# A two-layer graph network on eight cores: layer 0's first operands in five loads instead of nine

### Which function is being tuned?

```
for l in range(2):
    m_left, m_right = h @ W_left[l].T, h @ W_right[l].T
    u_left, u_right = h @ m_left.T / sqrt(384), h @ m_right.T / sqrt(384)
    u = u_left * triu(adj) + u_right * triu(adj, 1).T
    e = exp(u) * adj
    h_lin = h @ W_lin[l].T + b_lin[l]
    h = relu(layer_norm(e / (sum(e) + 1e-10) @ h_lin, ln_a[l], ln_b[l]))
return layernorm(x + h)          # x: 64 graphs x 128 nodes x 384 features, float32
```

### Which lines change?

Chunk 0 of the left weights and of x is loaded as before, each by itself. Chunks 1 and 2 of the left weights come in one load, as do those of x, and the right weights, three loads before, come in one. The semaphores follow: the rounding of chunk 1 or 2 waits for the joint load. The left weights' and x's chunks are 192 KB and 256 KB each.

```diff
--- before.py
+++ after.py
@@ -200,9 +200,10 @@
         def place(key):
             return (tile + c_bank)[TILE_BANK[key]]
 
-        x0_landed = [sem(f"x0_landed{c}") for c in range(HC)]
+        x0_landed = [sem(f"x0_landed{number}") for number in range(2)]
         x1_landed = sem("x1_landed")
-        w0_landed = [[sem(f"w0_landed{k}{c}") for c in range(HC)] for k in (LEFT, RIGHT)]
+        left_w0_landed = [sem(f"left_w0_landed{number}") for number in range(2)]
+        right_w0_landed = sem("right_w0_landed")
         lin0_landed = sem("lin0_landed")
         w1_landed = [sem(f"w1_landed{k}") for k in range(KINDS)]
         bias_landed = sem("bias_landed")
@@ -297,11 +298,12 @@
 
         @block.sync
         def _(sp):
-            for c in range(HC):
-                sp.dma_start(raw_w[0][LEFT][:, c], w_feat[0, LEFT, :, c]).then_inc(w0_landed[LEFT][c], DMA)
-                sp.dma_start(x_in[0][:, c], x_feat[0, :, c]).then_inc(x0_landed[c], DMA)
-            for c in range(HC):
-                sp.dma_start(raw_w[0][RIGHT][:, c], w_feat[0, RIGHT, :, c]).then_inc(w0_landed[RIGHT][c], DMA)
+
+            for number, chunks in enumerate((slice(0, 1), slice(1, HC))):
+                sp.dma_start(raw_w[0][LEFT][:, chunks], w_feat[0, LEFT, :, chunks])\
+                  .then_inc(left_w0_landed[number], DMA)
+                sp.dma_start(x_in[0][:, chunks], x_feat[0, :, chunks]).then_inc(x0_landed[number], DMA)
+            sp.dma_start(raw_w[0][RIGHT], w_feat[0, RIGHT]).then_inc(right_w0_landed, DMA)
             sp.dma_start(raw_w[0][LIN], w_feat[0, LIN]).then_inc(lin0_landed, DMA)
             sp.dma_start(bias[:], b_lin.partition_broadcast(P)).then_inc(bias_landed, DMA)
             sp.dma_start(triangles[:], triangles_in).then_inc(triangles_landed, DMA)
@@ -564,7 +566,7 @@
         @block.scalar
         def _(act):
             def first_weights_high(kind, c):
-                act.wait_ge(w0_landed[kind][c], DMA)
+                act.wait_ge(left_w0_landed[min(c, 1)] if kind == LEFT else right_w0_landed, DMA)
                 nc.scalar.activation(w_hi[:, 0, kind, c], raw_w[0][kind][:, c], ACT.Copy)\
                   .then_inc(w0_hi_done, 1)
 
@@ -778,7 +780,7 @@
         @block.vector
         def _(dve):
             def first_x_high(c):
-                dve.wait_ge(x0_landed[c], DMA)
+                dve.wait_ge(x0_landed[min(c, 1)], DMA)
                 nc.vector.tensor_copy(ht_hi[0][:, c], x_in[0][:, c]).then_inc(x0_hi_done, 1)
 
             def first_x_low(c):
```

### What does the profiler show before the change?

How to read it: one execution, slowest core, us unless ns; L and a number is a source line. 1 busy time by engine, 2 the same in 40 slices (tenths; PEclk the granted TensorE clock), 3 DMA queues, 4 the chain that set the end, 5 groups by cost and what they waited for, 6 DMA issues and landing times.

```text
span 121.4 us, 1785 instructions; the slowest of 8 cores (120.2 to 121.4 us)
## 1 busy us (share of the span) xinstructions
PE 108.4 (89%) x638; PEld 99.9 (82%) x638; DVE 88.2 (73%) x228; ACT 64.1 (53%) x132; POOL 10.3 (8%) x25
## 2 busy tenths in 40 slices
PE   5099999999999999999999999999999999999100
PEld 4087888999888889999888889999999999998000
DVE  0198269827989879798878553378698979997971
ACT  4135363224673739575733366273863246699940
POOL 3000000000002020000002200000022000422330
PEclk9999999999999999999999999999999999999965
DMA  3899999967000000002910000000000000003153
GB/s 86 208 286 334 311 350 291 254 152 88 1 0 3 0 0 5 0 0 61 399 61 0 5 0 0 0 0 0 5 0 0 0 3 5 0 8 122 53 207 130
DMA packets 4184, 10.40 MB, mean 86 GB/s; under 512 B 592, under 2 KB 2128, under 8 KB 4176
## 3 DMA queue, kind: packets, MB, share of 16 engines
q1 hardware_dynamic: 4176, 10.29, 28.0%
HBM read 8.72 MB, written 1.57 MB: 85 GB/s over the span
## 4 chain that ended last, share of the span: by engine, by line
PE 87%; DMA 4%; DVE 3%; issue 1%; POOL 1%; ACT 0%; POOLq 0%; SPq 0%; DVEq 0%
PE tile L335 17%; PE tile L336 17%; PE tile L337 17%; PE tile L357 7%; PE u_bank L335 5%; PE u_bank L337 5%; PE u_bank L336 5%; DMA x_in<-x_feat_dram 4%; PE c_bank L467 2%; PE c_bank L461 2%; PE c_bank L464 2%; PE tile L478 2%; PE c_bank L336 2%; PE c_bank L335 2%; PE c_bank L337 2%
## 5 line engine op out<-in xcount | busy, mean ns | idle before, releaser
L336 PE MATMUL tile<-ht_lo,w_hi 128*128 128x512 f32 (+1 forms) x72 | 24.3, 337 | 0.0
L335 PE MATMUL tile<-ht_hi,w_hi 128*128 128x512 f32 (+1 forms) x72 | 24.2, 336 | 0.0
L337 PE MATMUL tile<-ht_hi,w_lo 128*128 128x512 f32 (+1 forms) x72 | 24.2, 336 | 0.0
L335 PE MATMUL tile<-w_hi,ht_hi 128*128 128x384 f32 x48 | 16.4, 343 | 0.0
L337 PE MATMUL tile<-w_hi,ht_lo 128*128 128x384 f32 x48 | 16.1, 335 | 0.0
L336 PE MATMUL tile<-w_lo,ht_hi 128*128 128x384 f32 x48 | 16.1, 335 | 0.0
L337 PEld LDWEIGHTS tile<-ht_hi,w_lo 128*128 128x128 f32 x72 | 13.6, 189 | 1.5
L335 PEld LDWEIGHTS tile<-ht_hi,w_hi 128*128 128x128 f32 x72 | 13.6, 189 | 1.2
L336 PEld LDWEIGHTS tile<-ht_lo,w_hi 128*128 128x128 f32 x72 | 13.6, 189 | 1.2
L599 ACT ACTIVATE m_hi<-tile 128x512 fp32r<-128x512 f32 x15 | 8.7, 596 | 10.0 <-PE tile L337 7.8
L335 PE MATMUL u_bank<-m_hi,ht_hi 128*128 128x256 f32 x48 | 13.8, 288 | 0.0
(11 more groups left out here) (100 smaller groups left out, 219.9 us busy)
## 6 DMA issues: line engine op xcount, KB each, us to landing
residual<-x_tok_dram SPq DMA_DIRECT2D x2, 768.0 KB, 6.2
z<-w_feat_dram SPq DMA_DIRECT2D x6, 192.0 KB, 6.1
residual<-w_feat_dram SPq DMA_DIRECT2D x2, 576.0 KB, 14.8
out_dram<-residual SPq DMA_DIRECT2D x3, 384.0 KB, 2.4
adj<-adj_pair_dram SPq DMA_DIRECT2D x2, 512.0 KB, 10.4
x_in<-x_feat_dram SPq DMA_DIRECT2D x3, 256.0 KB, 5.2
x_in<-x_feat_dram SPq DMA_DIRECT2D x1, 768.0 KB, 10.4
hlin<-w_feat_dram SPq DMA_DIRECT2D x1, 576.0 KB, 7.8
```

What stands on the lines that cost most here:

```text
L335: nc.tensor.matmul(dst, lhs_hi, rhs_hi, start=first, stop=False)
L336: nc.tensor.matmul(dst, lhs_hi, rhs_lo, start=False, stop=False)
L337: return nc.tensor.matmul(dst, lhs_lo, rhs_hi, start=False, stop=last)
```

### How long did it take before?

| | us |
|---|---|
| time, median of 2 runs | 123.33 (123.2 to 123.46) |
| the profiled execution's own time | 123.24 |
| its span, slowest core (all cores) | 121.4 (120.2 to 121.4) |
| TensorE matmul busy in the span | 108.4 (89%) |
| VectorE busy | 88.2 (73%) |
| ScalarE busy | 64.1 (53%) |
| chain that ended last: TensorE / DMA / VectorE | 87% / 4% / 3% |

### What was predicted before the run?

The prediction took loading (the first x chunk's landing), then TensorE, as the bound where the change acts. It summed 0.0 for chunk 0, +0.2 us for x chunk 1 and 0.0 for the rest to 123.5 us, range 122.8 to 124.4 us.

### Did it help?

Change in run time: +1.5%.

The changed kernel is slower: its time over that of the kernel before is 1.015 (95% interval 1.0101 to 1.0199), about 1.9 us. The profiled execution took 125.29 us, with a span of 123.5 us on the slowest core, where the kernel before had 123.24 and 121.4 us. The ratio leaves out executions in which the cores of a die ran at a lower clock, and any more than 1.5% above the fastest of their kernel; three of the changed kernel's (126.37, 126.40 and 126.63 us) are out for the second reason alone, so the change is, if anything, worse than 1.5%.

A forecast was written before the change was run, and what follows sets the result against it.

The forecast's parts named there:

- The landing of the joint load: Layer 0's first projection: x chunks 1 and 2, loaded together, are both in near 9.2 us, an estimate.
- TensorE wants chunk 1 at 9.58 us: First projection: x chunk 1 rounded at about 9.65 us, TensorE loading its weights at 9.58 us; 0.1 to 0.3 us wait.
- the sum: Whole kernel: 0.0 for chunk 0, +0.2 us for x chunk 1, 0.0 for the rest, giving 123.5 us.
- The right weights, whole: Before the right projections: they land near 11 us, VectorE has until 14 us; any wait is small.
- Fewer issues give nothing: Load issue at the start: four SyncE issues fall away, but SyncE was ahead of the transfers; no gain on the path.
- An earlier first x chunk, 0.5 us and a faster kernel, from the longer rows of the joined loads: Kernel start, strongest opposing case: longer rows crowd x chunk 0 less, landing it 0.5 us earlier; kernel ends at 122.8 us.

### Why was the prediction wrong?

The prediction was 123.5 us with at most 0.3 us of new wait; the kernel was slower by 1.5% (1.0101 to 1.0199), about 1.9 us. Half of its mechanism was right: x chunk 1 arrives late when it is joined to chunk 2, and TensorE runs dry behind chunk 0. The size of that wait was wrong, and the larger term, the clock behind the wait, was missing.

The main cause: x's chunk 1, loaded jointly with chunk 2, comes after TensorE has finished chunk 0 on seven of the eight cores, and on some of them the idle time puts off the rise of TensorE's clock. With x alone loaded apart again the changed kernel was within noise of the kernel before (1.0016, 0.9987 to 1.0044); with x alone joined, in the kernel before, it was slower by 1.1% (1.0047 to 1.0175). Most of the price is not the wait but the clock behind it: with the wait left in place and six matmuls of zeros run in it, the changed kernel fell from 1.018 (1.014 to 1.022) to 1.0049 (1.0027 to 1.0072) on the same chip. Of 2.2 us, 1.6 us came back; the 0.6 us that stay are the wait and what the fillers cost, and no run parts the two.

**The landing of the joint load: right at the median, not on the core that counts.** It was put near 9.2 us; VectorE took it up at 8.90 to 10.10 us, median 9.4 us over the eight cores, and the 10.10 us are those of the slowest core.

**"TensorE wants chunk 1 at 9.58 us", so at most 0.3 us of wait: the step that failed first.** That was read on the slowest core of the kernel before, and on this core chunk 0 had landed last: TensorE started it at 6.00 us, the seven others at 4.79 to 5.25 us. Those were through chunk 0 about 0.8 us sooner and had so much less slack. After the change cores were idle for up to 1.61 us there, median 0.9 us, where 0.1 to 0.3 us was forecast. The core that limits a kernel before a change need not be the one that the change hits.

**The clock: not in the sum.** TensorE's pace in this stretch was 0.43 us for 512 columns (the 1.2 GHz level) at first and 0.23 us later (2.4 GHz). In the kernel before, TensorE worked on without a gap after its start, and 8 to 14 matmuls ran slow, depending on the core. With the wait, two cores finished the nine of chunk 0 at the low level, stood idle for 0.84 and 1.55 us, and ran about seven more at that level: their clock rose at 13.38 and 13.87 us, where without the change it rose at 8.49 to 11.16 us. The slowest core's account, from start of chunk 0 to the right projections: 8.31 us before on the then slowest core, 11.50 us after, so 3.19 us more. Chunk 0 with the wait behind it took 5.76 us instead of 4.00 us, 1.76 us more, and the 18 matmuls behind took 5.74 us instead of 4.31 us, 1.43 us more. The start itself was 1.18 us earlier (4.82 against 6.00 us), which leaves 2.01 us; the spans differ by 2.1 us. The sum had 0.2 us for the wait and nothing for the matmuls behind it.

The loss is a matter of timing within those microseconds. Cores that were at the high level already kept it through 1.61 us of idle time. With x alone joined, one core ran nine slow matmuls, was idle for 0.68 us and then went on at the high level at once; in another execution of the changed kernel a core did so after 2.21 us. On both the rise came within the idle time, 0.54 and 0.43 us after the last slow matmul. Which cores rise in time and which do not, no run here settles beyond that. The six cores that rose in time ran seven to ten slow matmuls, where 8 to 14 had run slow before, which pays for a part of their wait: the median core's span grew by 0.25 us only, the slowest by 2.1 us. The Trainium skill, "TensorE: Matmul & The Clock Gate", in "Part 1: The HAM clock gate (the "warmup" mystery)", says that the gate sets its level by how busy the array has been recently, and that the number of slow matmuls at the start differs between runs of one kernel; by that rule a gap ahead of the rise can put the rise off, and the trace agrees, with 8 to 14 slow matmuls before and up to 16 after.

**One in eight is enough.** The metric is the slowest of eight cores. Two cores of the profiled execution met the late clock, and they alone have spans over 121.5 us. The prediction worked with one core's timeline and a joint landing without spread.

**The right weights, whole: right.** They were put near 11 us and were taken up at 10.57 to 12.39 us, median 11.4 us. No wait came of them; joined alone, in the kernel before, they gave 0.9997 (0.9963 to 1.0031).

**Fewer issues give nothing: right, as far as seen.** SyncE was ahead of the transfers: on the slowest core it issued the joint load of x at 2.10 us, before the first x chunk was taken up at 4.34 us.

**An earlier first x chunk, 0.5 us and a faster kernel, from the longer rows of the joined loads: not borne out.** Chunk 0 of x was taken up at 3.96 to 4.90 us after, 4.31 to 5.52 us before, so it may have landed somewhat earlier, but with other arrangements of the later loads it scattered as much (3.99 to 5.38 us with x joined alone, 4.04 to 5.07 us with the right weights whole). No run tells whether the change moved it, and the end was later all the same.

Not tried: keeping TensorE busy from the kernel's start until chunk 0 is there. How much of this price would then be left is open.

### What carries over to other kernels?

Where a first product is fed chunk by chunk from loads in flight, joining loads takes the early chunk's landing away; compare the joint landing, with its spread, with the time at which the *earliest* core needs it, and not only on the core that ended last. A gap in TensorE's work before its clock has risen can cost more than the gap: price it by the matmuls that follow at the low level's duration. On several cores a loss that only some meet is paid in full.

### What did the runs show of the hardware that was not expected?

TensorE's first rise to 2.4 GHz came at 8.49 to 11.16 us in the kernel before. In two profiled executions of the changed kernel five cores ran nine matmuls at 1.2 GHz, were idle for 0.84 to 1.57 us, and ran six to eight more at that level; they rose at 13.38 to 13.87 us. Idle times of 0.41 to 1.61 us behind a rise were followed by 2.4 GHz at once, and so were 0.68 and 2.21 us within which the rise fell. Six matmuls of zeros, 256 columns each, whose result nobody reads, were enough: with them in the wait all eight rises came by 11.81 us, and the kernel was 1.3% faster than without. A printed granted clock of 1.00 is no proof of the high level at a kernel's start: until the first clock record there is none to read, and the pace of the matmuls tells the level.
